# The first group of heads without stacked queries and keys, with another order of conditioning, loads and last tile in an attention, adapter and stencil kernel

## The chip, the cores and the metric

The kernel runs on all 8 cores of one Trainium2 chip, one batch element to a core. The metric is the device time of the slowest core, in microseconds (us).

## The reference, cut to what matters

```python
# x: (8, 512, 512), bias: (8, 16, 512, 512), one conditioning step per batch element
x = rotate(x, theta, phi)                        # pairs of columns: cos and sin mixes
emb = silu(sin_emb(step)) @ W_ada + b_ada        # (1, 1024): scale and shift
x = ln(x) * (1 + scale) + shift
q, k, v = x @ Wq + bq, x @ Wk + bk, x @ Wv + bv  # 16 heads of 32
p = softmax(where(mask, -inf, q @ k.T / sqrt(32) + bias))
x = x + (p @ v) @ Wo + bo
x = x + gelu2((ln(x) * g2 + beta2) @ W1 + b1) @ W2 + b2    # 512 -> 2048 -> 512
x = ln(up(expert(gelu(x @ down.T))) + x) * gamma + beta    # adapter of width 128
x = maximum(f + dt * (second order stencils of A * f and B * f), 0), with f = x
```

## The kernel before, in words

Everything is written by hand in one program per engine with semaphores; there is no planner. The constants at the head of the file set what comes in which slot.

**Precision.** Products that need more than one pass write each operand as a rounded high part and a rest (fp32r); three products (high by high, high by rest, rest by high) make one. Wq, Wk, Wv and the conditioned x are split so. ScalarE rounds (round_weights, round_x), VectorE and GpSimd (POOL) form the rests.

**Head.** SyncE (SP) issues nearly all loads in one order; ScalarE's queue issues two of the four parts of W_ada. TensorE (PE) first runs WARM_UP[0] = 40 idle products (keep_warm, L917; each is two matmul instructions, as each fp32 product is). It then forms two rows of scale and shift, spread over all partitions, in ps_p: two products with ada_row (L924, one row deep), and eight with W_ada (L929). VectorE (DVE) rotates x, takes the layer norm's moments, and, once the rows are there (cond_made), applies them in two passes per tile of 128 tokens (L508, L510). PE turns each tile by four transposes (turn_tile, L826), ScalarE rounds it (L680), DVE takes the rest (L518). When all four tiles are rounded, PE projects group 0: 12 products each for q and k (project, L809), which ScalarE rounds and DVE completes (rest_q, rest_k, L520). The residual x + bo is made on POOL (L444).

**Attention.** There are 64 units: 4 groups of 4 heads, 4 tiles of queries (steps), 4 heads. One loop over slots runs on every engine. Slot t on PE holds scores(t) (L848), turn(t - 3) (four transposes, L861), and shares of other jobs: values, the projections of the next groups, context and spread each fourth slot (L877, L885), output. The biases stand in a ring of 5 steps (4 heads, 1 MB each): SP loads steps 0 to 4, ScalarE's queue the later ones, each when a step of the ring has been turned. For odd units POOL adds the mask to the bias (L431); for even ones PE does it with one bf16 product (L853). DVE adds bias and scores and takes the maximum (bias_and_max, L555), ScalarE takes the exponent (L697) and, with DVE, copies the turned probabilities (L706).

**Stacks.** For units from UNSTACKED = 8 on, the three products of a score are one product 96 rows deep. Its operands are q_stack and k_stack: the rows of one head (32) three times below each other, high, high, rest and high, rest, high. SP copies them by DMA, three per head and operand of 64 KB (stack, L389), so 24 for each group; STACK_AT says after which step. Units 0 to 7 take three products 32 rows deep straight from q_parts and k_parts. scores() waits for the stacks at unit 8 and at each group's first unit; round_q and round_k (both end in L680) of group g wait until the stacks of group g - 1 have landed, as they overwrite the source.

**W1.** The four quarters of W1 come into one buffer, are rounded by DVE (round_w1, L595, at slots W1_AT) and split by DVE or, for the first and last quarter, by POOL (rest_w1, L351); SP loads them after the steps W1_LOADED.

**Last stage.** After the two feed-forward layers each of four tiles (ORDER = 0, 3, 1, 2) passes the adapter (turn_x2, down, mix, widen on PE), a layer norm and the stencil. DVE makes row terms (row_fields, L1289 to L1298, L1309) and adds column terms (add_columns, L1331). The outputs of tiles 0 and 3 are summed on PE in first_out and last_out (add_to, L1459); those of tiles 1 and 2 on DVE and POOL in `centre`. ScalarE clamps the four (L1400) in the order ENDS = 1, 3, 2, 0, and SP stores them.

## Time and profile before

| | us |
|---|---|
| median of 3 runs | 306.77 |
| lowest and highest of these | 304.42, 316.91 |
| the profiled execution, its own time | 308.35 |
| its span, slowest core (core 7) | 306.6 |
| spans of all cores | 297.9 to 306.6 |
| PE busy of that span | 283.1 (92%) |
| DVE, ScalarE, POOL busy | 215.1, 148.7, 100.5 |
| DMA | 49.45 MB, mean 161 GB/s |

The rows below are of core 7. Starts count from its first instruction; "busy" of PE holds pipelined matmuls, so only gaps between starts show its pace. A granted clock of 1.00 is 2.4 GHz, 0.50 is 1.2 GHz. "issue" is an idle time that the profile gives no releaser for, which for PE includes waits for landed DMAs.

### The profile page before, as it was taken

What the parts mean: (1) busy time and instruction counts of PE and PEld (TensorE: products, weight loads), DVE (VectorE), ACT (ScalarE), POOL (GpSimd) and SP (SyncE); (2) the same over time, 40 slices, a digit from 0 to 9 for tenths busy, and PEclk for the clock granted to TensorE, in tenths of its full rate; (3) what the DMA queues carried; (4) which work ended last, traced back from release to release, by engine and by line L of the source; (5) the groups of instructions that cost most, each with busy time, mean ns of one, the idle gap of its engine ahead of it and who ended that gap; (6) DMA issues with size and microseconds to landing.
All of it is one profiled execution on the core that took longest, in us unless ns stands there. A gap on an engine that the chain in (4) does not pass through costs nothing. (4 is left out here: it accounts for less than half of the span.)

```text
span 306.6 us, 5303 instructions; the slowest of 8 cores (297.9 to 306.6 us)
## 1 busy us (share of the span) xinstructions
PE 283.1 (92%) x1941; PEld 211.3 (69%) x1941; DVE 215.1 (70%) x464; ACT 148.7 (49%) x297; POOL 100.5 (33%) x96
## 2 busy tenths in 40 slices
PE   7999999999799569998898999999999999998884
PEld 7748866667577347655566699888888777876341
DVE  3378633478376577679888872798873979796993
ACT  4744632177587527754878353566660312022113
POOL 1054798127202453215260220000000325527470
PEclk9979999999999959999999999999999999999959
DMA  7999999549999971994503003874308000110103
GB/s 142 361 287 344 316 320 214 133 108 255 293 275 297 298 231 31 315 308 118 212 0 139 2 0 73 247 291 150 137 4 306 0 0 5 32 35 1 35 0 137
DMA packets 25419, 49.45 MB, mean 161 GB/s; under 512 B 2841, under 2 KB 3365, under 8 KB 25138
## 3 DMA queue, kind: packets, MB, share of 16 engines
q1 hardware_dynamic: 19298, 36.53, 40.1%
q10 hardware_dynamic: 6096, 12.58, 14.0%
q8 instruction: 15, 0.25, 0.4%
q14 instruction: 10, 0.08, 0.1%
HBM read 41.74 MB, written 1.05 MB: 140 GB/s over the span
## 5 line engine op out<-in xcount | busy, mean ns | idle before, releaser
L555 DVE CUSTOM_DVE_ANT_0 at_probs<-shared,at_probs 128x512 f32<-128x512 f32 x64 | 44.0, 688 | 30.6 <-PE shared L853 24.5
L697 ACT ACTIVATE at_probs<-at_probs,at_neg_max 128x512 f32<-128x512 f32 x64 | 46.4, 725 | 26.9 <-DVE at_neg_max L555 26.6
L431 POOL TENSOR_TENSOR at_probs<-at_probs,at_masked_add 128x512 f32<-128x512 f32 x31 | 37.1, 1217 | 50.8 <-DMA at_probs<-in_fside_Bx16xSxS 50.8
L1456 PE MATMUL ff_acc<-weights,ff_act_hi 128*128 128x512 f32 x128 | 42.2, 411 | 0.0
L861 PE MATMUL at_ps_p<-padded,at_probs 128*128 128x128 f32 x256 | 39.5, 278 | 2.4 <-ACT at_probs_t L706 2.4
L998 PE MATMUL shared<-h_hi,weights 128*128 128x512 f32 (+1 forms) x152 | 41.0, 356 | 0.3 <-PEq L354 0.3
L861 PEld LDWEIGHTS at_ps_p<-padded,at_probs 128*128 128x128 f32 x256 | 32.3, 143 | 11.8 <-issue 6.5
L706 ACT COPY at_probs_t<-at_ps_p 128x512 f32<-128x512 f32 x48 | 27.9, 582 | 19.9 <-PE at_ps_p L861 19.6
L848 PE MATMUL shared<-at_k_stack,at_q_stack 96*128 96x512 f32 x56 | 30.0, 535 | 6.5 <-issue 6.5
L998 PEld LDWEIGHTS shared<-h_hi,weights 128*128 128x128 f32 x152 | 26.9, 188 | 4.6 <-issue 0.5
L1456 PEld LDWEIGHTS ff_acc<-weights,ff_act_hi 128*128 128x128 f32 x128 | 23.4, 188 | 6.2 <-issue 1.4
L998 PE MATMUL shared<-h_lo,weights 128*128 128x512 f32 (+1 forms) x76 | 27.0, 356 | 0.0
L1145 POOL TENSOR_TENSOR x<-x,ff_rows 128x512 f32<-128x512 f32 x4 | 6.3, 1578 | 60.6 <-PE ff_ps_t L1417 60.6
L1456 PE MATMUL ff_acc<-weights,ff_act_lo 128*128 128x512 f32 x64 | 25.3, 395 | 0.0
L809 PE MATMUL at_ps_m<-weights 128*128 128x512 f32 x84 | 25.3, 423 | 0.0
L1367 ACT ACTIVATE ff_act<-shared,columns 128x512 f32<-128x512 f32 x16 | 11.1, 691 | 19.7 <-PE shared L998 19.6
L848 PEld LDWEIGHTS shared<-at_k_stack,at_q_stack 96*128 96x128 f32 x56 | 10.8, 192 | 12.1 <-issue 10.4
L917 PE MATMUL at_ps_x<-padded 128*128 128x128 f32 x126 | 17.0, 296 | 1.6 <-POOL eps L417 1.6
L1220 DVE TENSOR_TENSOR ff_act_lo<-ff_act,ff_act_hi 128x512 fp32r<-128x512 f32 x16 | 11.0, 690 | 9.9 <-ACT ff_act_hi L1367 9.7
L917 PEld LDWEIGHTS at_ps_x<-padded 128*128 128x128 f32 x126 | 16.5, 212 | 2.1 <-POOL eps L417 1.6
L809 PE MATMUL at_ps_m<-at_wo,at_ctx_t 128*128 128x512 f32 x28 | 15.0, 617 | 2.7 <-DVE x L604 2.7
L877 PE MATMUL at_ps_x<-at_probs_t,at_v_sb 128*32 128x128 f32 x512 | 17.3, 276 | 0.0
(219 smaller groups left out, 533.1 us busy)
## 6 DMA issues: line engine op xcount, KB each, us to landing
at_probs<-in_fside_Bx16xSxS ACTq DMA_DIRECT2D x11, 1024.0 KB, 8.9
raw<-in_L_cond_W SPq DMA_DIRECT2D x6, 1024.0 KB, 8.5
at_probs<-in_fside_Bx16xSxS SPq DMA_DIRECT2D x5, 1024.0 KB, 18.6
ff_raw<-in_L_cond_W SPq DMA_DIRECT2D x2, 1024.0 KB, 6.1
at_q_stack<-at_q_hi SPq DMA_DIRECT2D x24, 64.0 KB, 6.6
at_k_stack<-at_k_hi SPq DMA_DIRECT2D x24, 64.0 KB, 7.1
at_w_ada<-in_L_cond_W_ada ACTq DMA_DIRECT2D x2, 512.0 KB, 7.4
x<-in_x SPq DMA_DIRECT2D x2, 512.0 KB, 9.2
```

What stands on the lines that cost most here:

```text
L431: g_.tensor_tensor(tile, tile, masked_add[:, s % T, :], ALU.add).then_inc(bias_masked, 1)
L555: v.tensor_tensor_reduce(tile, ps_s[u % SCORE_BANKS][:, :], tile, -1.0, 3.0e38, ALU.add, ALU.min, neg_max[s % 2][:, head:head + 1]).then_i ...
L697: nc.scalar.activation(tile, tile, ACT.Exp, scale=-1.0, bias=neg_max[s % 2][:, head:head + 1], accum_out=sums[s % 2][:, head:head + 1]).th ...
L706: nc.scalar.copy(probs_t[s % 2][:, head, :, :].rearrange("p t k -> p (t k)"), ps_p[u % 2][:, :]).then_inc(turned_taken[u % 2], 1)
L809: product = nc.tensor.matmul(job_bank(n)[:, :], lhs, rhs, start=(k == 0), stop=(k == len(products) - 1))
L848: product = nc.tensor.matmul(ps_s[u % SCORE_BANKS][:, :], lhs, rhs, start=(k == 0), stop=u in ON_POOL and k == len(products) - 1)
L861: last = nc.tensor.transpose(ps_p[u % 2][:, t * P:(t + 1) * P], probs[:, u % RING, t * P:(t + 1) * P], ident[:, :])
L877: last = nc.tensor.matmul(ps_ctx[s % 2][head * DH:(head + 1) * DH, :], v_sb[:, t, col:col + DH], probs_t[s % 2][:, head, t, :], start=(t = ...
L917: nc.tensor.matmul(ps_ctx[0], ident[:, :], ident[:, :], start=True, stop=True)
L998: last = nc.tensor.matmul(shared.banks[i % SCORE_BANKS][:, tokens], lhs, rhs, start=(k == 0 and tokens.start == 0), stop=(k == len(pairs) ...
L1367: nc.scalar.activation(out, ps_f[i % 3][:, :], ACT.Gelu_apprx_sigmoid, bias=columns[:, COL_B1 + i:COL_B1 + i + 1]).then_inc(gelu_made, 1)
L1456: last = nc.tensor.matmul(acc[n % 2][:, :], lhs, rhs, start=(i == 0 and k == 0), stop=(i == FT - 1 and k == 2))
```

## The change

- Group 0 has no stacks: UNSTACKED is 16, so units 8 to 15 too take three 32-row products, and 24 DMAs go. The stacks of group 1 for k are issued by ScalarE's queue in slots 4 to 7, one head in each.
- Head: all of W_ada is loaded by SP, ada_row second, the mask after Wq. PE forms scale and shift also as columns (cond_columns: 8 products of one moving column for ada_row and for each quarter of W_ada; 40 in all), ahead of the rows each time. DVE only standardises x (one pass). PE turns all four tiles into four banks, one per block of 128 features, so that scale and shift are applied per partition by ScalarE (round_x) and DVE (two passes per block). PE projects k first, then q. DVE, not ScalarE, rounds Wv, and it scales the residual (scale_residual, two passes per tile: tiles 0 and 1 ahead of rest_q(0), 2 and 3 in slots 0 and 1). The idle products are 24, 0, 0, 2, 2, 4 and no longer 40, 7, 4, 4, 4, 4.
- Loads: W1's first quarter after step 4 and no longer 2, its second after 8 and no longer 6; Wo, the experts and two of the four rows of attention_rows after step 4. W1's first quarter is rounded in slots 14 to 17, split by POOL ahead of unit 23.
- Last stage: the output of tile 1 (the last but one in ORDER) is summed on PE in mid_out: six more fp32 products. Two passes of add_columns, two adds of DVE and one of POOL go.

```diff
-UNSTACKED = 2 * GH
+UNSTACKED = T * GH
...
-W1_AT, W1_LOADED = (8, 30, 43, 53), (2, 6, 11, 14)
+W1_AT, W1_LOADED = (14, 30, 43, 53), (SLOTS - 1, 8, 11, 14)
+W1_FIRST_REST = 23
...
-WARM_UP, KEEP_WARM = (40, 7, 4, 4, 4, 4), (4, 6)
+WARM_UP, KEEP_WARM = (24, 0, 0, 2, 2, 4), (4, 6)
...
-        STACK_AT = {SLOTS - 1: [(g, which, heads) for g, which in ((0, 0), (0, 1), (1, 0)) for heads in (FIRST, SECOND)],
-                    SLOTS: [(1, 1, heads) for heads in (FIRST, SECOND)]}
+        STACK_AT = {SLOTS - 1: [(1, 0, heads) for heads in (FIRST, SECOND)]}
...
+                sp.dma_start(ada_row[:, :], a["L1_cond_b_ada"].rearrange("(o n) -> o n", o=1)).then_inc(row_in, 16)
                 for i in range(2):
                     sp.dma_start(x1[:, i * HX:(i + 1) * HX, :], by_rows(a["x"])[:, i * HX:(i + 1) * HX, :]).then_inc(x_in[i], 16)
-                load_ada(sp, 0)
-                sp.dma_start(ada_row[:, :], a["L1_cond_b_ada"].rearrange("(o n) -> o n", o=1)).then_inc(row_in, 16)
+                for i in range(DT):
+                    sp.dma_start(w_ada[:, i, :], a["L1_cond_W_ada"][i * P:(i + 1) * P]).then_inc(ada_in[i], 16)
...
-                    if s == 5:
+                    if s == SLOTS - 1:
                         sp.dma_start(wo[:, :, :], by_tiles("L1_cond_Wo")).then_inc(wo_in, 16)
-                    if s == 7:
                         sp.dma_start(shared.ids[:, :], a["expert_ids"].partition_broadcast(P)).then_inc(shared.expert_in, 16)
                         sp.dma_start(shared.experts[:, :, :], a["experts_t"]).then_inc(shared.expert_in, 16)
+                        sp.dma_start(rows[:, ROW_G2:ROW_BETA2 + 1, :], a["attention_rows"][ROW_G2:ROW_BETA2 + 1].partition_broadcast(P)).then_inc(norm_rows_in, 16)
...
+                def standardise(i):
+                    for t in range(i * HX, (i + 1) * HX):
+                        dve.wait_ge(rstd_made, t + 1)
+                        v.tensor_scalar(x1[:, t, :], x1[:, t, :], moments[:, t, 0:1], rstd[:, t:t + 1],
+                                        ALU.subtract, ALU.mult).then_inc(x_ready, 1)
...
+                def scale_residual(t):
+
+                    if t == 0:
+                        dve.wait_ge(job_filled, JOB_X + DT)
+                        dve.wait_ge(rows_made, 1)
+                    v.tensor_tensor(x1[:, t, :], x1[:, t, :], scale_row[:, :], ALU.mult).then_inc(residual_chain, 1)
+                    dve.wait_ge(residual_chain, t + 1)
+                    v.tensor_tensor(x1[:, t, :], x1[:, t, :], shift_row[:, :], ALU.add).then_inc(residual_scaled, 1)
...
+                for t in range(DT):
+                    dve.wait_ge(rounded, t + 1)
+                    v.scalar_tensor_tensor(unshifted[:, t, :], job_bank(JOB_X + t)[:, :], cond_cols[:, t:t + 1],
+                                           xt[0][:, t, :].bitcast(F32), ALU.mult, ALU.subtract).then_inc(unshifted_made, 1)
+                    dve.wait_ge(unshifted_made, t + 1)
+                    v.tensor_scalar(xt[1][:, t, :], unshifted[:, t, :], cond_cols[:, DT + t:DT + t + 1], None, ALU.add).then_inc(job_taken, 1)
...
+                dve.wait_ge(raw_in[2], 16)
+                v.tensor_copy(wv[0], raw_v).then_inc(values_rounded, 1)
+                for t in range(HX):
+                    scale_residual(t)
                 rest_q(0)
                 rest_k(0)
...
+                act.wait_ge(cond_made, 1)
+                nc.scalar.copy(cond_cols[:, :], ps_cols).then_inc(cond_taken, 1)
+                round_weights(raw_in[1], raw_k, wk)
+                act.wait_ge(cond_taken, 1)
+                for t in range(DT):
+                    round_x(t)
+                round_weights(raw_in[0], raw_q, wq, DH ** -0.5)
...
+                    if GH <= t < 2 * GH:
+                        stack(act, 1, 1, [t % GH])
...
-                    if u == UNSTACKED or g and u % (T * GH) == 0:
+                    if g and u % (T * GH) == 0:
...
+                def cond_columns(lhs, rhs, start=False, stop=False):
+
+                    for n in range(2 * DT):
+                        last = nc.tensor.matmul(ps_cols[:, n:n + 1], lhs[:, n * P:(n + 1) * P], rhs, start=start and n == 0,
+                                                stop=stop and n == 2 * DT - 1)
+                    return last
+
                 pe.wait_ge(ones_made, 2)
...
+                cond_columns(ada_row, ones[:, 0:1], start=True)
+                cond_rows(ones[:, :], ada_row, start=True)
                 pe.wait_ge(waved, 3)
                 for t in range(DT):
                     pe.wait_ge(ada_in[t], 16)
...
+                    columns = cond_columns(w_ada[:, t, :], silu[:, t:t + 1], stop=t == LAST)
+                    if t == LAST:
+                        columns.then_inc(cond_made, 1)
+                    made = cond_rows(silu[:, t:t + 1].to_broadcast([P, P]), w_ada[:, t, :], stop=t == LAST)
+                made.then_inc(rows_made, 1)
...
+                add_to(mid_out, ident[:, :], dn(0), start=True)
                 pe.wait_ge(rows_made, 2 * LAST)
                 add_to(first_out, ident[:, :], up(1))
+                pe.wait_ge(centre_made, CENTRES[LAST - 1])
+                add_to(mid_out, ident[:, :], centre[:, ORDER[LAST - 1], :])
+                pe.wait_ge(diagonals_made, 5)
+                pe.wait_ge(edge_chain, 4 * LAST)
+                add_to(mid_out, half_diagonal[:, :], cols[:, 0, 2:W])
+                add_to(mid_out, half_diagonal[:, :], cols[:, 1, 0:D]).then_inc(cols_read, 1)
                 keep_warm(0)
...
+                add_to(mid_out, ident[:, :], up(ORDER[LAST]))
                 pe.wait_ge(slope_diagonals_made, 2)
                 pe.wait_ge(row_chain, ROW_STEPS * T)
+                add_to(mid_out, ident[:, :], last_slope, stop=True).then_inc(mid_filled, 1)
                 add_to(last_out, slope_diagonals[1], last_slope, stop=True).then_inc(out_filled, 1)
                 add_to(first_out, slope_diagonals[0], last_slope, stop=True).then_inc(out_filled, 1)
```

## Rows read from the trace of the kernel before

**Rows 1.** Busy time of each engine in stretches, with granted clock and DMA share.
```profile
core 7: us, PE busy (x) PEld busy (x) DVE busy (x) ACT busy (x) POOL busy (x), PEclk, DMA share, GB/s
...
15.80:19.10 3.30, 3.30 (x5) 1.33 (x4) 3.23 (x8) 1.73 (x2) 1.98 (x4) 0.50 0.96 242
...
64.40:76.60 12.20, 12.20 (x139) 9.34 (x137) 10.87 (x31) 9.53 (x26) 7.42 (x6) 1.00 0.80 217
76.60:78.90 2.30, 0.03 (x1) 0.01 (x1) 0.59 (x4) 1.88 (x5) 0.47 (x1) 1.00 1.04 296
...
102.70:110.00 7.30, 1.11 (x8) 0.60 (x6) 4.66 (x10) 4.42 (x11) 2.85 (x3) 0.86 1.02 306
107.90:114.70 6.80, 4.58 (x16) 3.28 (x17) 4.64 (x12) 1.32 (x4) 3.46 (x3) 0.50 0.78 236
...
292.30:299.00 6.70, 5.44 (x11) 2.63 (x10) 5.98 (x8) 1.17 (x3) 5.50 (x4) 0.50 0.00 0
```

**Rows 2.** The same view, over the DMA load of the attention.
```profile
54.00:62.00 8.00, 8.00 (x37) 5.53 (x36) 3.46 (x8) 1.46 (x5) 0.76 (x1) 1.00 0.50 125
...
76.00:114.00 38.00, 29.10 (x289) 21.81 (x288) 23.16 (x71) 23.41 (x58) 11.81 (x10) 0.92 1.01 286
```

**Rows 3.** Timeline of the waits at units 16, 30 and 32.
```profile
78.89 0.19 PEld L848 LDWEIGHTS shared<-at_k_stack,at_q_stack 96*128 96x128 f32 x1 [2.50 <-issue]
...
99.94 0.58 SPq L389 DMA_DIRECT2D at_k_stack<-at_k_hi  x1
...
103.99 0.69 ACT L680 ACTIVATE at_q_hi<-at_ps_m,at_bq 128x512 fp32r<-128x512 f32 x1 [3.59 <-DMA at_q_stack<-at_q_lo]
...
110.12 0.77 PE L848 MATMUL shared<-at_k_stack,at_q_stack 96*128 96x512 f32 x1 [4.20 <-issue]
```

**Rows 4.** Timeline of the head: row products, idle products, transposes.
```profile
12.98 0.29 PEld L924 LDWEIGHTS at_ps_p<-at_ada_row,at_ones 1*128 1x128 f32 x2 [0.51 <-DVE at_ada_row L486]
...
19.69 4.03 PE L929 MATMUL at_ps_p<-at_w_ada,at_silu 128*128 128x512 f32 x9
...
23.56 1.72 PE L917 MATMUL at_ps_x<-padded 128*128 128x128 f32 x14
...
29.67 0.66 PE L826 MATMUL shared<-padded,x 128*128 128x128 f32 x4
```

**Rows 5.** Timeline of DVE and PE to the first scores, and one later rounding.
```profile
30.13 1.88 DVE L518 TENSOR_TENSOR weights<-shared,weights 128x512 fp32r<-128x512 f32 x3
...
31.93 2.28 DVE L535 SCALAR_TENSOR_TENSOR weights<-at_ctx_t,weights 128x2048 fp32r<-128x2048 f32 x1
...
37.55 0.75 DVE L520 SCALAR_TENSOR_TENSOR at_first_k_lo<-shared,columns,at_first_k_hi 128x512 fp32r<-128x512 f32 x1
...
39.44 0.49 PE L848 MATMUL shared<-at_first_k_hi,at_first_q_hi 32*128 32x512 f32 x1
...
66.54 0.42 DVE L595 CAST weights<-raw 128x512 fp32r<-128x512 f32 x1
```

**Rows 6.** Timeline of weight loads: units 6 and 7 (32 rows), 8 and 9 (96 rows).
```profile
61.48 0.18 PEld L848 LDWEIGHTS shared<-at_first_k_hi,at_first_q_hi 32*128 32x128 f32 x1 [0.17 <-issue]
...
62.37 0.10 PEld L853 LDWEIGHTS shared<-at_masked_add,at_ident_bf 128*128 128x128 bf16 x1 [0.36 <-issue]
...
63.13 0.18 PEld L848 LDWEIGHTS shared<-at_first_k_hi,at_first_q_hi 32*128 32x128 f32 x1 [0.17 <-issue]
...
64.41 0.19 PEld L848 LDWEIGHTS shared<-at_k_stack,at_q_stack 96*128 96x128 f32 x1
...
65.31 0.19 PEld L848 LDWEIGHTS shared<-at_k_stack,at_q_stack 96*128 96x128 f32 x1
```

**Rows 7.** Timeline of the last stage.
```profile
287.33 1.51 DVE L1331 SCALAR_TENSOR_TENSOR raw<-ff_cols,ff_half_dt,raw 128x512 f32<-128x512 f32 x1
...
288.76 0.68 DVE L1245 TENSOR_TENSOR x<-ff_ps_u,x 128x512 f32<-128x512 f32 x1
...
301.22 1.02 PE L1459 MATMUL shared<-ff_mix_grid,ff_low 128*128 128x512 f32 x2
```

More of the change, by code:

```diff
@@ L338, in job_bank @@
                 return ps_m
-            return ps_x[1] if n > JOB_K0 else ps_s[2]
+            return ps_x[1] if n > JOB_K0 else ps_x[0]
         def in_shape(bank, out):
@@ L344, in stacks_landed @@
         def stacks_landed(engine, g, which):
-            engine.wait_ge(stacked[g % 2][which], STACKS * (g // 2 + 1))
+            engine.wait_ge(stacked[g % 2][which], STACKS * ((g - 1) // 2 + 1))
         def rest_w1(engine, ops, q, tiles=range(DT)):
@@ L352, in rest_w1, with stack @@
                                   ALU.subtract).then_inc(shared.w1_split, 1)
+        def stack(engine, g, which, heads):
+            parts, out, order = ((q_parts(g), q_stack, (0, 0, 1)), (k_parts(g), k_stack, (0, 1, 0)))[which]
+            job = (job_q, job_k)[which](g)
+            engine.wait_ge(job_taken, job + 1)
+            if g >= 2:
+                engine.wait_ge(scores_ready, (g - 1) * T * GH)
+            for head in heads:
+                for row, part in enumerate(order):
+                    engine.dma_start(out[g % 2][row * DH:(row + 1) * DH, head, :].bitcast(F32),
+                                     parts[part][head * DH:(head + 1) * DH, :].bitcast(F32)).then_inc(stacked[g % 2][which], 16)
         with nc.Block() as block:
@@ L488, in _, with rotate @@
                 v.tensor_copy(ident_bf[:, :], ident[:, :]).then_inc(consts, 1)
-                for i in range(2):
+                def rotate(i):
                     half = slice(i * HX, (i + 1) * HX)
@@ L1055, in feed_forward @@
         slope, first_out, last_out = ps_f
+        mid_out = acc[0]
         last_slope = mix_grid[:, :]
@@ L1328, in add_columns @@
                     else:
-                        dve.wait_ge(sums, n + 1)
+                        dve.wait_ge(sums, LAST if n == LAST else n + 1)
                     neighbours_of = cols[:, 0, 2:W] if u == 0 else cols[:, 1, 0:D]
@@ L1396, in _ @@
                         tile = (last_out if t else first_out)[:, :]
+                    elif t == ORDER[LAST - 1]:
+                        act.wait_ge(mid_filled, 1)
+                        tile = mid_out[:, :]
                     else:
```

148 lines of the change are left out of this document (67 added, 81 removed).

## The prediction

> **What bounds the kernel now.** I read the spans of all cores first: 297.9 to 306.6 us, the slowest is core 7, and no die stands apart, so the rows are its. Then the busy time by stretches, the waits of the weight loads, and the timeline wherever a stretch showed a gap. PE starts no scores before 39.44 us [rows 5]. From there it is the bound for most of the attention: from 64.4 to 76.6 it is busy all 12.2 us, and then has nothing from 76.6 to 78.9 [rows 1]. What it lacks there is the stacks of group 1: the load of unit 16 starts at 78.89 after 2.50 us idle, with no releaser but a landing [rows 3]. A second hole is from 102.7 to 110.0, where PE works 1.1 us of 7.3 [rows 1]: ScalarE waits 3.59 us for the q stacks of group 2 to land before it may round the next queries (103.99), and PE waits 4.20 us for the k stacks before unit 32 (110.12) [rows 3]. The reader is to see that the DMA engines are full from 76 to 114 (share 1.01) while from 54 to 62 they are half idle (0.50) [rows 2]. After the hole the granted clock is 0.50 from 107.9 to 114.7, that is 1.2 GHz, and PE works 4.58 us in it [rows 1]. At the end both the DVE chain and PE's sums finish together, near 302 us [rows 7].
>
> The sum is made on the span of 306.6; the profiled execution took 308.35 as a whole and the median of the runs is 306.77, so I add the sum to the median. About 2% (6.1 us) is what a measurement of this kernel can tell from no change.
>
> **Head: PE's own chain, +0.4 us.** The idle products end 0.3 to 0.5 us before 12.98 [rows 4], at about 12.5. Sixteen fewer are 32 instructions at 0.11 each ((1.72 - 0.28) / 13, [rows 4]): the 24 end at about 8.9. ada_row, second in SP's order, is there by then. Then come 40 one-column products of two instructions each. The trace has none. Their weights are 128 columns wide; two such loads, 0.18 long each, fit in 0.29, so 0.11 from start to start [rows 4]. I take 80 x 0.11 = 8.8 us. Below, they could vanish behind the row products (0); above, each could cost what an instruction with 512 columns does, 0.43 ((4.03 - 0.59) / 8, [rows 4]), 34 us. The load is the nearest row, as a column product is a load with hardly anything behind it. The row products are the same 20 instructions, 8.6 us. 8.9 + 8.8 + 8.6 = 26.3. Before, the clock fell to 0.50 from 15.8 to 19.1 [rows 1] right after the one-row products of 12.98; the changed head has such products and the thin column products back to back, so I keep one such stretch, 3.4 us at half pace, 1.7 lost: 28.0. W_ada, alone on one queue behind x, and x itself (standardised in one pass per tile without waiting for the rows) come sooner than that. Sixteen transposes and 8 idle instructions at 0.11 are 2.6: the last is done at 30.7, against 29.67 + 0.66 = 30.3 before [rows 4].
>
> **Head: DVE behind it, +3.8 more.** Before, the rests of x ended at 32.0, Wq's rest (2.28) followed, and the last rest before the scores ended at 38.3 [rows 5]; the scores waited 1.1 us longer, for the projection ahead of them on PE. After: rounding of the first block 0.6 (31.3); four blocks of two passes, 0.63 to 0.7 for the one from PSUM (1.88 / 3, [rows 5]) and 0.4 for the one from SBUF (0.42, [rows 5]), 1.1 each, 4.4 (35.7); Wq's rest 2.3 (38.0); the rounding of Wv, at most 4 x 0.42 = 1.7, as one instruction I take 1.4 (39.4); four passes of scale_residual at 0.65, 2.6 (42.0); rest_q and rest_k 1.5 (43.5). PE is done with its projections about a us earlier. First scores at 43.6, not 39.44: **+4.2 in all** for the head. The single cover is gone here: each us of PE's chain is now a us of the start, as all of DVE's work waits for the last transpose, where before it followed tile by tile. POOL's split of Wv starts at 39.4 and takes under 6 us; the values are wanted in slot 1, about 48.
>
> **Slots 0 to 7, +0.3.** PE's work in them is the same. scale_residual(2) and (3) lie in DVE's gaps. ScalarE issues 12 more DMAs at 0.58 each [rows 3], 1.7 us a slot in slots 4 to 7. Behind them stand the exponent of the next unit and the copies of the turned tiles, and PE's turn waits for these three slots later; slots 4 and 5 are long, 6 and 7 are about 1.5. ScalarE falls behind by some 3 us and PE has about that much slack. 0 to 3 us; I take 0.3.
>
> **Units 8 to 15, +5.6.** An unstacked unit with the mask product takes 63.13 - 61.48 = 1.65 us, one without it 64.41 - 63.13 = 1.28; a stacked one with the mask takes 65.31 - 64.41 = 0.90 [rows 6]. So +0.75 where I can compare like with like. One without mask has no idle load before its follower only because that is a 96-row one; before another 32-row unit add the 0.17: some 0.65. 8 x 0.70 = 5.6, all on the path, as PE has no idle time there [rows 1]. Low end 3.6, two products at 0.23 each; high end 6.0.
> The 0.36 of idle time after a 32-row product [rows 6] is what separates 3.6 from 5.6. The Trainium skill (TensorEngine Tiling (Array Packing), Key Properties) says that a change of the tiling mode drains TensorE. By that rule two drains per unit come back in units 8 to 15, and with it the sum is 5.6, without it 3.6. The trace agrees with the rule in units 6 and 7.
>
> **The stall at unit 16, -2.3.** The stacks of group 1 no longer queue behind the 24 of group 0: q's are issued after step 4, k's from slot 4, over 10 us ahead of unit 16. What is late next is nothing: PE goes on at its own pace.
>
> **The hole before unit 32, -5.7 and -2.3.** Wo and the experts (2 MB) leave the full stretch of 76 to 114 us for the half idle one at 54; at the 286 GB/s there [rows 2] they are 7 us of it. With 24 stack DMAs gone too, the queues drain, and the stacks of group 2 land in a few us. PE idles 7.3 - 1.1 = 6.2 us now [rows 1]; I leave 0.5, as the last k stacks are still issued only some 9 us before unit 32 (SP's wait is for the same turned units). Without the hole the clock should hold: 4.58 us of work at half pace [rows 1] is 2.3 too long. The first quarter of W1, moved past this, is rounded in slots 14 to 17, where DVE has room, and POOL's split ends well ahead of unit 23. SP's later issues all keep their place behind a turned unit. Between 0 and -8.5.
>
> **Last stage, -0.5.** DVE loses a pass that held it to 288.76 instead of 287.33 [rows 7] (1.4) and two adds after the last slope (2.4). But PE gets six products, 12 instructions of 0.43. Four fill the gap ahead of the edge rows and push the rest by about 0.2, two stand before the last product, which ends at 302.2 [rows 7]: +1.9. In return the stretch at half clock from 292.3 to 299.0, in which PE works 5.44 us [rows 1], should not come, as PE is busy ahead of it: -2.2. Between -3.5 (DVE alone) and +1.9.
>
> **Sum:** 4.2 + 0.3 + 5.6 - 2.3 - 5.7 - 2.3 - 0.5 = -0.7, so 306.1 us.
>
> **Rivals.**
> 1. *The clock stays at half through the conditioning (slower).* Place: PE from 12.4 us to the last transpose. For it: the clock fell after one-row products before, and in the new head full row products make up only half of PE's time. Against: in the trace a half-clock stretch in the head ended after the row products alone. Price: 64 column instructions at 0.22 and 16 row instructions at 0.85 are 27.7 us from 12.4, to 40.1, then 24 x 0.22 = 5.3: the transposes end at 45.4, not 30.7. 306.1 + 14.7 = 320.8. It decides once the granted clock is still 0.50 when the second quarter of W_ada is multiplied.
> 2. *The column products are cheap (faster).* Their loads overlap with what runs before, at half my price (-4.4), and no half-clock stretch comes (-1.7): 300.0. For it: loads lie beside matmuls everywhere else. Against: with one column there is nothing to lie beside. With the drains absent too it is 298.0.
> 3. *The hole before unit 32 stays (slower).* The k stacks of group 2 are issued by the same waits, and the second quarter of W1 now goes ahead of them. 306.1 + 5.7 + 2.3 = 314.1. Against: 2 MB less in the same queues.
>
> **How the numbers follow.** Forecast 0.46 (alone 302 to 311), rival 1 0.18, rival 2 0.28, rival 3 0.08. The forecast's own spread puts a little on either side of 2%. Faster by over 2% (under 300.6): 0.30; within 2%: 0.46; slower: 0.24. The range goes from rival 2 with the drains absent, 298.0, to near rival 1, 320.0.
>
> **What would show it.** Right: last transpose near 30.7, first scores near 43.6, unit 16 without a wait and some 6 us later than 78.9, unit 32 near 110 as before, granted clock 1.00 from there on, mid_out's product just ahead of the last two. Wrong: a column instruction far from 0.11; a second stretch at 0.50 in the head; ScalarE's DMAs stretching slots 6 to 9; k stacks of group 2 landing after PE is ready for them.

## The result, and the profile after

The changed kernel takes 329.56 us (median of 4 runs, 326.91 to 329.89), the kernel before 306.32 beside it. The ratio is 1.071 (95% interval 1.064 to 1.079): slower by 23 us between the medians, or 21.8 by the ratio, where 306.1 us was forecast. Some executions of either kernel fall into a slower state, in which cores of one die or both show a lower clock than the others, so every ratio here compares only executions outside it, against the kernel before as it ran beside that kernel, while a time in us is the median of all of them. The measured time lies outside the range of the forecast, and what the prediction called rival 1 is what happened. The profiled execution took 326.91, its span is 325.1, and the slowest core is now core 2. First the spans and mean clocks of all cores, then core 2 by stretches.

```profile
core 0: 311.7 us, clock 0.981
core 1: 318.1 us, clock 0.970
core 2: 325.1 us, clock 0.947
core 3: 320.5 us, clock 0.954
core 4: 321.8 us, clock 0.944
core 5: 314.4 us, clock 0.978
core 6: 321.1 us, clock 0.947
core 7: 312.5 us, clock 0.984
```

```profile
core 2: us, PE busy (x) PEld busy (x) DVE busy (x) ACT busy (x) POOL busy (x), PEclk, DMA share, GB/s
10.00:14.40 4.40, 4.40 (x27) 3.13 (x27) 4.33 (x11) 2.27 (x4) 2.00 (x4) 1.00 1.01 301
14.40:21.20 6.80, 6.80 (x22) 4.73 (x22) 2.70 (x7) 0.00 (x0) 1.65 (x4) 0.51 0.99 291
21.20:28.10 6.90, 6.90 (x22) 4.83 (x22) 0.00 (x0) 0.00 (x0) 0.00 (x0) 0.50 1.02 341
28.10:34.90 6.80, 6.80 (x22) 4.73 (x21) 0.00 (x0) 0.00 (x0) 0.00 (x0) 0.50 0.96 272
34.90:41.80 6.90, 6.90 (x21) 4.73 (x22) 0.00 (x0) 1.98 (x2) 2.58 (x1) 0.50 0.99 337
41.80:48.60 6.80, 5.67 (x35) 4.05 (x33) 3.95 (x7) 4.87 (x6) 1.96 (x1) 1.00 0.36 132
48.60:55.40 6.80, 6.11 (x15) 4.78 (x15) 6.63 (x8) 3.00 (x3) 2.62 (x1) 0.50 0.00 1
```

Read the clock column first. PE is busy without a gap from 10.0 to 41.8 us, and for 27.3 of these 31.8 us at 0.50, which is 1.2 GHz. In the kernel before it was 3.3 us there on core 7 [rows 1], and 0 to 6.8 on the eight cores. DVE, ScalarE and POOL have next to nothing to do from 21 to 35 us: all wait for the eight columns. Four cores show this (2, 3, 4, 6: 27 to 31 us at half, last transposes ending at 43.9 to 44.8). The other four have 6.8 us at half and end them at 33.0 to 33.6. So the cores split in two groups, 10 us apart, that run the same instructions. What decides in which group a core falls is open. Now the timeline of PE on core 2: the first column products at full clock, one quarter of W_ada, the last transposes.

```profile
10.03 1.94 PE L966 MATMUL at_ps_x<-at_ones,at_ada_row 1*128 1x1 f32 x16
...
33.72 3.41 PE L966 MATMUL at_ps_x<-at_silu,at_w_ada 128*128 128x1 f32 x16
...
36.99 3.76 PE L960 MATMUL at_ps_p<-at_w_ada,at_silu 128*128 128x512 f32 x4
...
43.47 0.49 PE L985 MATMUL shared<-padded,x 128*128 128x128 f32 x3
```

Sixteen column instructions take 1.94 us at full clock, 0.11 to 0.12 each as forecast, and 3.41 at half. A quarter of W_ada is 6.8 us. In the other group the same alternation of column and row products runs at full clock once the low stretch is over (19.8 us on core 7), and a quarter takes 3.5:

```profile
19.80 1.84 PE L966 MATMUL at_ps_x<-at_silu,at_w_ada 128*128 128x1 f32 x16
```

Behind the last transpose stands DVE's chain, here on core 2 again:

```profile
44.54 0.75 DVE L550 SCALAR_TENSOR_TENSOR at_rot<-at_ps_m,at_cond_cols,weights 128x512 f32<-128x512 f32 x1 [26.79 <-ACT weights L767]
45.33 0.49 DVE L553 TENSOR_SCALAR weights<-at_rot,at_cond_cols 128x512 fp32r<-128x512 f32 x1
...
49.28 2.28 DVE L556 SCALAR_TENSOR_TENSOR weights<-at_ctx_t,weights 128x2048 fp32r<-128x2048 f32 x1
51.48 1.22 DVE L558 CAST weights<-at_probs_t 128x2048 fp32r<-128x2048 f32 x1
52.62 0.68 DVE L526 TENSOR_TENSOR x<-x,at_ps_p 128x512 f32<-128x512 f32 x1
...
56.16 0.75 DVE L537 SCALAR_TENSOR_TENSOR at_first_q_lo<-at_ps_m,at_bq,at_first_q_hi 128x512 fp32r<-128x512 f32 x1 [0.82 <-ACT at_first_q_hi L708]
```

Four pairs at 1.18, then 2.28, 1.22 and four passes of 0.68: each near its forecast (1.1, 2.3, 1.4, 0.65). In front of rest_q DVE waits again, 0.82 us, as ScalarE's rounding ahead of it comes late, and 2.48 us in front of unit 0. PE gets one block of x from DVE every 1.18 us and idles up to 0.7 us in between, and after that its clock is at half a second time (48.6 to 55.4) while the projections run.

The stages by the start of DVE's pass over units 0, 8, 16, 32 and 63 (L555 before, L580 after), for the slowest core of either profile and as the median of all eight cores, in us:

```
                      slowest core            median of 8
                   before  after  diff     before  after  diff
to unit 0            40.8   60.4  +19.6      40.3   53.6  +13.3
units 0 to 8         24.4   25.1   +0.7      24.4   25.1   +0.7
units 8 to 16        14.5   17.6   +3.1      12.6   17.6   +5.0
units 16 to 32       31.7   28.4   -3.3      28.6   28.5   -0.1
units 32 to 63       55.3   54.6   -0.7      55.4   52.6   -2.8
unit 63 to the end  139.9  139.0   -0.9     139.6  139.0   -0.6
```

The left half sums to the 18.5 us between the spans. For the stages behind the head the right half is the one to read, as an experiment below shows. Units 32 to 63 are 2.8 us shorter at the median, and the traces say where most of it comes from. Behind the hole before unit 32 seven cores of the kernel before ran 3.4 to 6.8 us at half clock, and now only core 1 does. The time that clocks of 0.50 cost within units 32 to 63 falls from 1.65 us to nothing at the median, and PE's idle time there from 3.5 to 2.65.

Unit 16 needs no wait any more. Unit 32 still has one, of 1.0 to 4.2 us on the eight cores (3.0 to 4.6 before); here core 7, the last k stack's issue and the load that uses it, then the stretches around it:

```profile
113.14 0.57 SPq L366 DMA_DIRECT2D at_k_stack<-at_k_hi  x1
...
119.35 0.19 PEld L879 LDWEIGHTS shared<-at_k_stack,at_q_stack 96*128 96x128 f32 x1 [2.29 <-issue]
```

```profile
112.00:117.00 5.00, 5.00 (x65) 3.94 (x64) 3.86 (x11) 3.73 (x10) 2.29 (x2) 1.00 0.93 272
117.00:120.00 3.00, 0.92 (x6) 0.49 (x5) 3.00 (x7) 2.15 (x6) 2.57 (x2) 1.00 0.41 41
```

The clock stays at 1.00 behind it on this core; before it was 0.50 there [rows 1]. In the last stage the stretch from 292.3 to 299.0 of the kernel before had 5.44 us of PE's work, at 0.50 [rows 1]. The stretch that lies as far from the end of core 7's span (14.3 us) is now all work at full clock:

```profile
298.20:304.90 6.70, 6.70 (x30) 3.82 (x30) 6.56 (x11) 0.00 (x0) 5.17 (x4) 1.00 0.00 0
```

### The profile page after: what moved, and what is told of

It reads as the page before. It is cut to its first block and busy times, and to the rows that moved or that the text cites. A ratio compares the mean times of both kernels' runs of the same rounds, so it can differ in the third digit from the quotient of the medians.

```text
span 325.1 us, 5362 instructions; the slowest of 8 cores (311.7 to 325.1 us)
## 1 busy us (share of the span) xinstructions
PE 306.2 (94%) x1971; PEld 226.2 (70%) x1987; DVE 217.0 (67%) x470; ACT 147.4 (45%) x296; POOL 98.5 (30%) x95
## 5 line engine op out<-in xcount | busy, mean ns | idle before, releaser
L580 DVE CUSTOM_DVE_ANT_0 at_probs<-shared,at_probs 128x512 f32<-128x512 f32 x64 | 43.8, 686 | 32.3 <-remote 16.5
L894 PE MATMUL at_ps_p<-padded,at_probs 128*128 128x128 f32 x256 | 38.8, 274 | 2.7 <-ACT at_probs_t L734 1.4
L894 PEld LDWEIGHTS at_ps_p<-padded,at_probs 128*128 128x128 f32 x256 | 31.2, 141 | 11.5 <-issue 4.7
L734 ACT COPY at_probs_t<-at_ps_p 128x512 f32<-128x512 f32 x48 | 27.9, 582 | 22.0 <-PE at_ps_p L894 21.7
L879 PE MATMUL shared<-at_k_stack,at_q_stack 96*128 96x512 f32 x48 | 25.6, 534 | 2.3 <-issue 2.1
L840 PE MATMUL at_ps_m<-weights 128*128 128x512 f32 x84 | 26.6, 447 | 0.0
L550 DVE SCALAR_TENSOR_TENSOR at_rot<-at_ps_m,at_cond_cols,weights 128x512 f32<-128x512 f32 x1 | 0.8, 751 | 26.8 <-ACT weights L767 26.8
L840 PE MATMUL at_ps_x<-weights 128*128 128x512 f32 x60 | 16.9, 417 | 1.8 <-DVE weights L553 1.4
L840 PEld LDWEIGHTS at_ps_m<-weights 128*128 128x128 f32 x84 | 16.3, 210 | 3.4 <-issue 0.8
```

Source lines behind the costliest of these rows:

```text
L580: v.tensor_tensor_reduce(tile, ps_s[u % SCORE_BANKS][:, :], tile, -1.0, 3.0e38, ALU.add, ALU.min, neg_max[s % 2][:, head:head + 1]).then_i ...
L734: nc.scalar.copy(probs_t[s % 2][:, head, :, :].rearrange("p t k -> p (t k)"), ps_p[u % 2][:, :]).then_inc(turned_taken[u % 2], 1)
L840: product = nc.tensor.matmul(job_bank(n)[:, :], lhs, rhs, start=(k == 0), stop=(k == len(products) - 1))
L879: product = nc.tensor.matmul(ps_s[u % SCORE_BANKS][:, :], lhs, rhs, start=(k == 0), stop=u in ON_POOL and k == len(products) - 1)
L894: last = nc.tensor.transpose(ps_p[u % 2][:, t * P:(t + 1) * P], probs[:, u % RING, t * P:(t + 1) * P], ident[:, :])
```

## The experiments

**First round: one part at a time.** My theory after the result was that the one-row products of b_ada, right behind the idle products, lower the clock, and that it then keeps itself down.

*One-row products last.* In the changed kernel:

```
-                cond_columns(ada_row, ones[:, 0:1], start=True)
-                cond_rows(ones[:, :], ada_row, start=True)
                 pe.wait_ge(waved, 3)
                 for t in range(DT):
                     ...
+                cond_columns(ada_row, ones[:, 0:1], stop=True).then_inc(cond_made, 1)
+                cond_rows(ones[:, :], ada_row, stop=True).then_inc(rows_made, 1)
```

> The changed kernel with its one-row products (b_ada, eight columns and two rows) behind the four quarters of W_ada instead of ahead of them; the same 60 products in all. My theory: the half clock of 27 us on cores 2, 3, 4 and 6 starts with the one-row products that stand right behind the idle products, and then keeps itself up, as column and row products alternate at half pace. So here the granted clock is 1.00 through all four quarters, the last transpose of x ends at 32 to 35 us on every core instead of 44, and the kernel takes 314 to 318 us, 10 to 14 less than the changed kernel. Rival: the thin column products lower the clock by themselves, whatever stands ahead of them; then it is 0.50 from the first or second quarter on some cores again, the transposes end near 44 there and the time is 325 to 330.

335.9 us, ratio 1.090 (1.084 to 1.096): worse than the changed kernel and than the rival's 325 to 330, and my theory fell. Core 0 is at half for 41 us from 11.6 on, its transposes end at 52.6; of the other cores three have 34 to 38 us at half. The stretches of core 0:

```profile
8.00:11.60 3.60, 0.72 (x7) 0.53 (x5) 1.92 (x4) 3.35 (x5) 0.00 (x0) 1.00 1.06 332
11.60:25.20 13.60, 12.69 (x39) 9.35 (x40) 8.09 (x17) 3.36 (x6) 3.65 (x8) 0.50 1.01 301
25.20:38.90 13.70, 13.70 (x41) 9.52 (x40) 0.00 (x0) 0.00 (x0) 0.00 (x0) 0.50 0.96 280
38.90:52.60 13.70, 13.70 (x48) 9.97 (x47) 0.00 (x0) 2.53 (x3) 4.52 (x1) 0.50 0.44 152
```

Ahead of 11.6 PE worked only 0.72 us of 3.60, so here the fall follows on an idle engine, and no one-row product stands before the fourth quarter's end. Through the column and row products that follow the clock stays where it is, as the rival said.

*Columns formed once.* Only the rows are multiplied with W_ada; ScalarE copies one partition of both to SBUF, and eight one-column products of depth one turn them into columns:

```
+                    if j == 2:
+                        pe.wait_ge(row_copied, 2)
+                        cond_columns(ada_row, ones[:, 0:1], start=True, stop=True).then_inc(cond_made, 1)
...
+                for c, row in enumerate((scale_row, shift_row)):
+                    nc.scalar.copy(ada_row[:, c * D:(c + 1) * D], row[0:1, :]).then_inc(row_copied, 1)
```

> The changed kernel with the columns formed once: the row products of b_ada and the four quarters run alone, ScalarE copies one partition of both rows to SBUF, and eight one-column products of depth one, between the second and third tile's transposes, turn them into columns: 16 thin instructions instead of 80. My theory: 7 us of PE time in the conditioning go and the clock is at half for no more than one stretch of 3.4 to 6.8 us: last transpose near 30 us on every core, first scores near 46, 308 to 312 us. Rival, that the late clock is the one-row products' doing however few thin ones follow: still a half clock of over 10 us on some cores, 318 to 325. Second rival, that the slowdown sits behind the transposes (the DVE chain) or in the 32-row units: over 318 though the transposes end near 30.

320.7 us, ratio 1.037 (1.032 to 1.042). The transposes end at 24.7 to 27.9 on all cores, earlier than in the kernel before (28.3 to 33.3), and no core has more than 6.8 us at half ahead of them. But unit 0 starts at 45.2 (median), 18 us behind the last transpose, and units 8 to 16 take 24.1 us instead of 17.6. Two new waits do this. The first, on core 2, is DVE's single-source pass beside POOL's split of Wk:

```profile
26.80 4.58 POOL L438 TENSOR_TENSOR weights<-at_probs_t,weights 128x2048 fp32r<-128x2048 f32 x1 [6.46 <-ACT weights L763]
...
28.21 3.45 DVE L553 TENSOR_SCALAR weights<-at_rot,at_cond_cols 128x512 fp32r<-128x512 f32 x1
...
32.36 0.49 DVE L553 TENSOR_SCALAR weights<-at_rot,at_cond_cols 128x512 fp32r<-128x512 f32 x1
```

The same instruction takes 0.49 us alone and 3.45 while POOL works, to the end of POOL's. The second lies between DVE's passes over units 9 and 10 (72.1 and 82.6 us) of the same core: ScalarE needs 5.38 us to issue one bias load right behind nine of its twelve stack DMAs, and does no copy for 6.31 us. PE's next transposes wait 4.7 us for that copy. The issue takes 3.8 to 5.4 us on all eight cores; in the kernel before it takes 0.4.

```profile
70.54 5.38 ACTq L324 DMA_DIRECT2D at_probs<-in_fside_Bx16xSxS  x1
...
75.96 0.59 ACT L734 COPY at_probs_t<-at_ps_p 128x512 f32<-128x512 f32 x1 [6.31 <-issue]
```

*Only unstacked*, in the kernel before:

```
-UNSTACKED = 2 * GH
+UNSTACKED = T * GH
...
-        STACK_AT = {SLOTS - 1: [(g, which, heads) for g, which in ((0, 0), (0, 1), (1, 0)) for heads in (FIRST, SECOND)],
+        STACK_AT = {SLOTS - 1: [(1, 0, heads) for heads in (FIRST, SECOND)],
...
-            engine.wait_ge(stacked[g % 2][which], STACKS * (g // 2 + 1))
+            engine.wait_ge(stacked[g % 2][which], STACKS * ((g - 1) // 2 + 1))
```

> The kernel before with only the first group's stacks taken out (units 8 to 15 by three 32-row products, no stack DMAs of group 0); head, loads and last stage as before. My theory: units 8 to 15 cost 3 to 5 us more, the stall of unit 16 goes (2.3) and most of the hole before unit 32 (3 to 6): 303 to 308 us, the same as before. Rival: the 32-row units carry a large part of the slowdown, and the clock or the hole gives nothing back: 312 or more.

312.9 us, ratio 1.013 (1.007 to 1.018): 3.9 us slower, between theory and rival. Units 8 to 16 take 17.2 us on every core, where the kernel before has 11.9 to 14.5. The undisturbed 11.9 is 5.3 less, and the stretch ahead of it, which has unit 8's own products, grew by 0.7: 6.0 for eight units, 0.75 each (0.70 was forecast). Against it the change had core 7's stall of 2.6 us to give back (14.5 less 11.9), but only 0.7 on the median core. Units 16 to 32 take 27.9 instead of 28.6. Core 7 became 4.4 us faster (302.2) and core 5 the slowest (310.6). So the slowest core of one profile carries stalls that the others don't have, and once they are gone another core sets the time: that is why the median column above is the one to read. Of core 7's 4.4 us, 1.2 lie in the head, where it had no stretch at half this time.

*The whole change but its head.* The kernel above, with ScalarE's stacks, the moved loads and the new last stage as in the change:

```
+                    if GH <= t < 2 * GH:
+                        stack(act, 1, 1, [t % GH])
...
-W1_AT, W1_LOADED = (8, 30, 43, 53), (2, 6, 11, 14)
+W1_AT, W1_LOADED = (14, 30, 43, 53), (SLOTS - 1, 8, 11, 14)
```

> The whole change except for its head: the head of the kernel before (loads of W_ada, conditioned x, idle products, rounding of weights as before), with the first group unstacked, ScalarE issuing four of group 1's stacks, the moved loads of Wo, experts, W1 and norm rows, and the new last stage. My theory: the head is all of the slowdown, so 302 to 307 us. Rival: ScalarE's DMAs and the moved loads lengthen slots 4 to 31: 311 or more.

Ratio 1.010 (1.006 to 1.014) on a base of 309: 3.2 us slower, near the rival's 311 and not the gain I expected. With 1.071 for the whole change, the head costs 1.0712 / 1.0104, that is 6.0% or 18.4 us, all but some 3 of the 21.8 that the ratio stands for.

**Second round: what in the head.**

*The column products in the kernel before*, unused by anything:

```
+                cond_columns(ada_row, ones[:, 0:1], start=True)
                 for c, out in enumerate((scale_row, shift_row)):
...
                     pe.wait_ge(ada_in[t], 16)
+                    cond_columns(w_ada[:, t, :], silu[:, t:t + 1], stop=t == DT - 1)
```

> The kernel before with nothing but the 40 column products of the changed head added at the same places of its conditioning; their results are used by nothing. It was 306.8 to 309 us without them. My theory by now: they cost 8.8 us of PE time, and, alternating with the row products, they lower the granted clock by themselves: 0.50 for 7 us on some cores and for over 20 on others, transposes of x ending at 34 to 36 and 42 to 45 us instead of 28 to 33, and the time up by 6 to 14: 315 to 322. Rival: thin products cost only their own PE time and the clock stays as it was (3.4 us at half): transposes near 38 at most, first scores 8 later, 313 to 316 with all cores alike. Second rival: what lowered the clock came with the loads or with x being ready earlier; then 309 to 312.

328.2 us, ratio 1.061 (1.047 to 1.076): as much as the whole head costs, from this alone, and more than my 315 to 322. Cores 1, 3, 5, 6 and 7 have 27 to 34 us at half and end the transposes at 51.1 to 55.8; cores 0, 2 and 4 have 7 to 10 and end them at 40.9 to 42.6. Later stages are as in the kernel before. Core 1:

```profile
16.80:30.40 13.60, 13.60 (x40) 8.99 (x40) 6.40 (x14) 3.82 (x2) 7.91 (x9) 0.50 1.01 332
30.40:44.10 13.70, 13.70 (x42) 9.57 (x42) 0.00 (x0) 0.00 (x0) 0.00 (x0) 0.50 1.01 314
44.10:50.90 6.80, 6.80 (x20) 4.73 (x21) 2.22 (x4) 0.00 (x0) 0.00 (x0) 0.50 0.52 185
```

*All rows first, then all columns*, in the changed kernel:

```
                 made.then_inc(rows_made, 1)
+                cond_columns(ada_row, ones[:, 0:1], start=True)
+                for t in range(DT):
+                    columns = cond_columns(w_ada[:, t, :], silu[:, t:t + 1], stop=t == LAST)
+                columns.then_inc(cond_made, 1)
```

> The changed kernel with the same products in another order: all ten row products first, then all forty column products in one block. My theory: it is the mixture that keeps the clock down for long; the rows alone run with at most one or two stretches at half as in the kernel before, and the 8.8 us of columns behind them bring one more. Transposes end at 33 to 38 us on every core, none at 44, and the time is 317 to 323, 6 to 12 less than the changed kernel. Rival: the order does not matter, the columns hold the clock at half as soon as it falls: transposes near 44 on the slow cores, 326 to 330.

326.7 us, ratio 1.059 (1.049 to 1.069). No core has the transposes at 44 (35.8 to 42.8), but the time is the rival's. On core 2 the columns begin at 22.6 us, at full clock. It falls at 25.5, with PE busy throughout, and stays at half for 17 us, through all columns left and the transposes:

```profile
18.60:25.50 6.90, 6.90 (x36) 4.45 (x34) 1.24 (x3) 0.00 (x0) 1.16 (x3) 0.99 1.01 343
25.50:42.50 17.00, 17.00 (x81) 17.00 (x82) 0.00 (x0) 2.46 (x3) 3.08 (x1) 0.50 1.02 304
```

So the mixture is not needed: the clock fell 2.9 us into a block of column products alone, without an idle time, and stayed down through the rest of it.

*Columns once, freed of both waits*: POOL's split of Wk waits for DVE's pairs, and SyncE issues the stacks again.

```
                 pool.wait_ge(weights_rounded, KEYS_ROUNDED)
+                pool.wait_ge(job_taken, JOB_X + DT)
...
-                    if GH <= t < 2 * GH:
-                        stack(act, 1, 1, [t % GH])
```

> The kernel with the columns formed once, with two things mended that its trace showed: POOL splits Wk only behind the four pairs of DVE passes (its 4.6 us lay over the first single-source pass of DVE, which took 3.45 us instead of 0.49), and SyncE issues all stacks of group 1 again (a 1 MB bias load behind them took ScalarE 5.4 us to issue, and PE waited 4.7 for it in slots 12 to 14). My theory: first scores 3 to 4 us earlier (near 41 to 42, as in the kernel before), units 8 to 15 in 17.5 us instead of 24, and 310 to 313 us as against 320.7. Rival: DVE's pass waits for something else and ScalarE is merely replaced by SyncE's wait: 316 to 321.

313.8 us, ratio 1.021 (1.014 to 1.027), just above the 310 to 313 that I expected. The issue wait is gone (units 8 to 16 in 17.4), the head is not: unit 0 at 45.3. The wait for POOL only moved to the next single-source pass, now 5.58 us where it had been 1.22:

```profile
29.31 6.47 POOL L440 TENSOR_TENSOR weights<-at_probs_t,weights 128x2048 fp32r<-128x2048 f32 x1 [11.94 <-DVE weights L555]
...
31.29 5.58 DVE L560 CAST weights<-at_probs_t 128x2048 fp32r<-128x2048 f32 x1
```

The Trainium skill (SBUF — State Buffer, SBUF: two separate sides) says that VectorE and GpSimd take a shared pair of ports as an exclusive lock for a whole instruction, among others when VectorE runs a two-port mode. Both traces agree: 0.49 against 3.45, and 1.22 against 5.58.

*Moved loads and last stage without the unstacking*, in the kernel before:

```
-W1_AT, W1_LOADED = (8, 30, 43, 53), (2, 6, 11, 14)
+W1_AT, W1_LOADED = (14, 30, 43, 53), (SLOTS - 1, 8, 11, 14)
...
-                    if s == 5:
+                    if s == SLOTS - 1:
                         sp.dma_start(wo[:, :, :], by_tiles("L1_cond_Wo")).then_inc(wo_in, 16)
-                    if s == 7:
```

> The kernel before with the moved loads (Wo, experts and the first quarter of W1 at step 4, norm rows last, W1 rounded in slots 14 to 17) and the new last stage; head and stacks of both groups as before. My theory: the last stage gives 0.6 to 0.8, the loads lengthen the wait for group 1's stacks before unit 16 (they now lie in one queue with 2 MB more) about as much as they shorten the one before unit 32: 306 to 310, the same as before. Rival: the moved loads alone take the hole before unit 32 away (3 to 6 us): 302 to 304. Other rival: they are what costs the 3 us that the change without its head costs: 311 or more.

321.5 us, ratio 1.046 (1.038 to 1.054). This is on the side of the other rival (311 or more), but far above the 3 us that it was to explain. On core 7 the load of unit 16 waits 15.72 us: group 1's k stacks are now issued behind Wo, experts and a quarter of W1, 3 MB, and behind group 0's stacks as well.

```profile
92.75 0.29 PEld L851 LDWEIGHTS shared<-at_k_stack,at_q_stack 96*128 96x128 f32 x1 [15.72 <-issue]
```

Without group 0's stacks the same loads cost next to nothing there, also where SyncE issues all of group 1's stacks behind them (17.4 us from unit 8 to 16 in e2_once_freed, 17.2 with the old loads in e1_unstack_only): this edit needs the unstacking.

**Third round: is there a better version?**

*Loads later.* The kernel before with its last stage changed and

```
-W1_AT, W1_LOADED = (8, 30, 43, 53), (2, 6, 11, 14)
+W1_AT, W1_LOADED = (8, 34, 44, 54), (2, 10, 12, 15)
...
-                    if s == 7:
+                    if s == STEPS - 1:
                         sp.dma_start(shared.ids
```

> The kernel before with loads taken out of the full stretch of 76 to 114 us by moving them behind it, not ahead of it: W1's second quarter issued at step 10 instead of 6 (rounded from slot 34), its third and fourth at 12 and 15 instead of 11 and 14, ids and experts at step 15 instead of 7; and the new last stage. Head and stacks as before. My theory: 2 MB less stand in the queue ahead of group 2's stacks, so the hole before unit 32 shrinks by 2 to 5 us, often with the half clock behind it, units 8 to 15 stay as they were, and the last stage gives 0.6 to 0.8: 301 to 305 us where the kernel before has 307 to 309. Rival: the stacks of group 2 land late because they are issued late, not because of what is queued ahead of them; then the hole stays and the time is 306 to 308.

Ratio 0.990 (0.981 to 0.998), some 3 us less than the kernel before, between the theory and the rival. Units 16 to 32 take 26.6 us instead of 28.6, the last stage 0.8 less, units 32 to 63 1.0 more. The interval leaves out 1, but the gain is smaller than 2%. Unit 32 still waits 2.00 us on core 7, so part of the hole stays though the queue ahead is lighter.

*A third head*: columns once, ScalarE rounding Wk ahead of the row copies and Wv itself, all else as before. Against the kernel with the columns formed once:

```
+                round_weights(raw_in[1], raw_k, wk)
                 act.wait_ge(rows_made, 1)
...
-                v.tensor_copy(wv[0], raw_v).then_inc(values_rounded, 1)
+                nc.scalar.copy(wv[0], raw_v).then_inc(values_rounded, 1)
```

> The kernel before with a third head: the changed kernel's loads, one-pass standardising and transposes, the columns formed once from the finished rows (16 thin instructions), ScalarE rounding Wk ahead of the row copies so that POOL's split of it is over before DVE's single-source passes, ScalarE rounding Wv. Stacks, loads of W1, Wo and experts, and last stage as before. My theory: nothing is left that waits for POOL, the first scores come 0 to 3 us earlier than in the kernel before (DVE starts unit 0 at 38 to 42 us), and the time is 304 to 308. Rival: DVE's four pairs behind the last transpose (4.7 us where the kernel before has 2.4) and the one-row products still cost more than the four standardising passes save: unit 0 at 43 or later, 309 to 312.

Ratio 1.003 (0.999 to 1.007). Unit 0 starts at 40.6 (median), against 40.3: this head starts unit 0 as early as the old one, not earlier, and the time is the same. The last transpose ends 2.9 us sooner (27.0 for 29.9), and from there to unit 0 it takes 3.3 longer (13.7 for 10.4).

*Both together.*

> Both of the kernels above together: the third head, the later loads and the new last stage. If each theory holds the gains add, as they lie in different stages: 299 to 304 us. If the head gives nothing, 303 to 308; if the loads give nothing, 303 to 307.

Inconclusive: the six runs lie between 309.6 and 320.7 us and give no usable ratio. In the profiled one (309.6) unit 0 starts at 40.9, units 16 to 32 take 27.6 and the last stage 138.4 at the median, so each part is in place, but whether the gains add stays open.

*The twin of the column products.* The kernel before with forty idle products at the same places; the edit is shown against the kernel with the column products:

```
-nc.tensor.matmul(ps_x[1][:, n:n + 1], lhs[:, n * P:(n + 1) * P], rhs, ...)
+nc.tensor.matmul(ps_x[1][:, 0:P], ident[:, :], ident[:, :], start=True, stop=True)
```

> The twin of the run with the forty column products in the kernel before: at the same places stand forty idle products instead (128 columns of the identity moved against the identity), so 80 instructions more as there, each with the same 128 columns of weights, but with 128 columns moved instead of one. At full clock an instruction of either kind takes 0.11 us. My theory: it is the one moved column that leaves TensorE's clock at half, not the number of instructions or of weight loads. So no core has more than the 3.4 to 6.8 us at 0.50 that the kernel before has in its head, the transposes end near 38 to 42 on all cores (9 us later than before), and the time is 314 to 318, some 10 less than with the column products. Rival: any 80 small instructions between the row products do it: stretches of 20 us and more at 0.50 again, transposes at 51 to 56 on some cores and 324 to 330.

319.2 us, ratio 1.037 (1.027 to 1.048); 318 had been the upper end. No core has more than 3.4 us at half in the head, and the transposes end at 37.5 to 41.5, each as expected. Core 1:

```profile
20.00:28.00 8.00, 8.00 (x45) 5.43 (x44) 3.31 (x7) 1.91 (x1) 6.00 (x6) 1.00 0.99 320
28.00:36.00 8.00, 8.00 (x51) 6.09 (x50) 0.99 (x2) 0.00 (x0) 0.79 (x1) 1.00 0.99 330
```

With as many instructions and as many weight loads, moving 128 columns instead of one, the clock is at 1.00 here. So neither the number of instructions nor their place makes the long stretch at half: it comes with the thin products. One thing more differs in the twin: its weights are the identity and not W_ada, and W_ada with 128 moved columns was not run. Eighty more instructions alone push the median end of the transposes from 29.9 to 39.5; with thin products it is 52.1, by the clock. In the whole time the first is 3.7% and both together 6.1%. These two intervals touch (1.027 to 1.048 and 1.047 to 1.076), and the second rests on two executions, so the difference of the two kinds rests on the clock and the transposes of the eight cores, where it is plain, and not on the two times.

## Why the prediction was wrong

**The step that failed** is the clock in "Head: PE's own chain": "I keep one such stretch, 3.4 us at half pace". It was 27 to 31 us on four cores. The prediction named the place, the price and the sign to look for: rival 1 had the transposes at 45.4 (measured 43.9 to 44.8), decided by the clock in the second quarter of W_ada (0.50). It was given 0.18, on the ground that a stretch in the head of before had ended after the row products. But there only row products followed. I looked for what had lowered the clock and not for what stood there when it rose: nothing but full row products, which the new head no longer has in one run. That this is what raised it is my reading; core 7 of the changed kernel came back to full clock in the middle of the mixed products too. Nor are the one-row products, which I blamed there and again after the result, needed for the fall (e1_ada_last).

**How much of the miss it is.** The head came out at +18.4 us where +4.2 was forecast, all that follows it at +3.2 where -4.9 was. So of a miss of some 22 us 14 are the head's and 8 the rest's. With the rest's miss alone the time would be about 314, inside the range; the head's alone gives about 320, its upper end.

**PE time of the columns.** 0.11 an instruction at full clock is right (0.11 to 0.12). On the cores with 6.8 us at half the transposes ended at 33.0 to 33.6, not 30.7: the low stretch was twice as long there (1.7 more), and the idle products ended at 9.2 to 9.8, not 8.9. The first scores of core 7, one of these, started at 47.7 where 43.6 was forecast; those of core 2 at 59.0.

**DVE behind it.** Every pass has its forecast length. From the last transpose to unit 0 it is 15.9 us (median), and it was 10.4: 5.5 more, where 3.8 was forecast. What was left out is the second stretch at half clock, during the projections (on core 7 from 40.1 to 43.5). On core 3, which has none, it is 14.1 us, 3.7 more than before, as forecast; on core 5, the other without one, it is 14.8, and on the six cores that have one 15.1 to 16.4. It comes after PE has starved between the pairs, but cores 3 and 5 have the same pairs, so why it comes was not shown.

**Units 8 to 15 and the stall.** 6.0 for the forecast 5.6 (e1_unstack_only), so the sum with the drains was the right one of the two (3.6 without). With the stall of 2.3, units 0 to 16 came out at +3.8 between the slowest cores, 3.6 forecast. That agreement is luck of the core: the stall was core 7's own, and at the median these units cost +5.7.

**The hole before unit 32** was the second wrong term: -8.0 forecast, where units 16 to 32 came out at -3.3 between the slowest cores and at nothing at the median. Its part for the clock, -2.3, did come back: within units 16 to 63 the time lost at half clock fell by some 2.5 us at the median, most of it behind unit 32. Its part for the wait, -5.7, did not: PE idles 3.55 us from unit 16 to 32 at the median, and it was 3.7, with 6.6 on core 7, on which I had built. Unit 32 waits 2.29 us on core 7, not 0.5, as the last k stack is issued 6 us ahead of its use, and its fellows behind a quarter of W1 (rival 3's mechanism, in small). The wait itself is 1.4 us shorter at the median, but 1.3 of new waits for ScalarE and DVE stand in the same units. And 3.1 of the 31.7 us from unit 16 to 32 were core 7's own (median 28.6).

**ScalarE's stacks, 0.3.** In the changed kernel they cost no more than that (17.6 us from unit 8 to 16; 17.4 with SyncE's stacks, e2_once_freed). It was luck: in e1_cols_once a bias load behind the same stacks blocked ScalarE for 4 to 5 us on all cores. That its head is 8 us earlier does not explain it, as e1_old_head starts unit 0 earlier still (42.3), issues the same stacks from ScalarE, and its bias load takes 0.4 us. What holds the load in one and not in the other is open.

**Last stage**, -0.5: -0.6 at the median, and the stretch at half clock did go. The parts behind the -0.5 don't quite add up to it (+1.9 and -2.2, and 5.44 us at half pace is 2.7 and not 2.2), and they were not measured apart.

Rival 1's 320.8 was still 9 us too low, since it stood on the sum's -4.9 for all that follows the head; that is +3.2 (e1_old_head), and the second fall of the clock comes on top.

## What to carry to other kernels

Count what a product moves, not only how long it takes: in kernels with products of one moved column TensorE stayed at 1.2 GHz for 27 to 41 us on four or five of the eight cores, and the slowest core sets the time. Where a column is wanted of a row that is computed anyway, form it once at the end: the clock had no long stretch at half there (e1_cols_once, e3_new_head), though neither kernel is faster than the one before. Read a stall that an edit is to remove on all cores, and before an engine is given a transfer to issue, ask what stands in its queue behind it.

## What the runs showed of the hardware

- One kernel's cores split in two groups by the clock alone: 6.8 or 27 to 31 us at half in the head, and spans of 311.7 to 318.1 or 320.5 to 325.1, from the same instructions.
- A DMA's issue can hold its engine: 5.38 us on ScalarE for a bias load behind nine stack DMAs, whose issue takes 0.4 in the kernel before.
- POOL waits for DVE too: its split of Wk took 6.47 us where DVE's pass of 2.28 us over Wq had started 0.23 us ahead of it (e2_once_freed), and 4.55 where DVE was idle (core 2 of the changed kernel).
